# Four-layer graph network in fp32: the adjacency load is moved behind the swap and the token prefetch in the DMA queue

## The edit

In `turn`, which is run for every group of every stage, the adjacency load of a stream is issued behind its swap and its token prefetch, instead of ahead of them. Waits and sizes of all transfers stay as they are.

```diff
     def turn(i):
         for s in range(STREAMS):
             store_and_reload(s, i - 2)
-            adjacency(s, i)
             swap_quarters(s, i)
             tokens(s, i + 1)
+            adjacency(s, i)
```

## What the kernel has to compute

```python
h = jnp.maximum(_layernorm(x, axis=-1), 0.0)
x = x + _L0_gnn_ref(h, adj, ...)        # two inner layers: exp(u) * adj, normalised, times h_lin
h = jnp.maximum(_layernorm(x, axis=-1), 0.0)
x = x + _L1_gnn_ref(h, adj, adj, ...)   # attention, 12 heads: adj + adj is added to the scores
h = jnp.maximum(_layernorm(x, axis=-1), 0.0)
x = x + _L2_gnn_ref(h, adj, ...)        # attention, 12 heads: adj is added to the scores
h = jnp.maximum(_layernorm(x, axis=-1), 0.0)
x = x + _L3_gnn_ref(h, adj, ...)        # two inner layers: softmax * adj, upper/diagonal/lower parts
# inside _L3: 
#   delta = a * adjacency_matrix
#   attn = delta / (jnp.sum(delta, axis=-1, keepdims=True) + 1e-10)
#   ctx = (attn * upper) @ hl + diag_a * hs + (attn * lower) @ hr
```

## Where the time went without the edit

| | before |
|---|---|
| median of 3 runs | 2776.4 us (2772.37 to 2777.54) |
| profiled execution | 2776.4 us, span 2774.6 us |
| first stage, 0 to 790 us: TensorE, VectorE, GpSimd busy | 770.52, 574.98, 204.63 us |
| attention, 790 to 1930 us: the same | 1097.30, 967.78, 653.87 us |
| last stage, 1930 to 2775 us: the same | 811.34, 639.12, 648.94 us |
| one turn of the last stage, 2223.00 to 2273.70 us: the same | 49.77, 38.94, 39.74 us |
| granted TensorE clock in the three stages | 0.99, 0.98, 1.00 |

### One profiled run, no edit

The page is one execution under the profiler, slowest core; times in us unless marked ns, Lnnn a source line. Parts: engine busy times, 40 slices in busy tenths (PEclk is TensorE's granted clock), DMA queues, the critical chain, the costliest instruction groups (busy, mean ns, idle before and its releaser), DMA issues.

```text
span 2774.6 us, 85451 instructions
## 1 busy us (share of the span) xinstructions
PE 2679.2 (97%) x33582; PEld 2470.2 (89%) x33582; DVE 2181.9 (79%) x4130; ACT 1224.4 (44%) x2007; POOL 1507.4 (54%) x2499
## 2 busy tenths in 40 slices
PE   7999999999998999999999999999999999999997
PEld 7988888888887999999989999998888888888886
DVE  5777777767768888888877888888777777777776
ACT  3343333333333454554544554554544444444453
POOL 2232222322214566666555666665787777778776
PEclk9999999999999999999999999999999999999999
DMA  5332232332323433333344333333223222132221
GB/s 166 103 101 93 78 110 70 97 96 76 112 65 114 147 123 123 120 121 123 113 131 141 123 123 120 121 121 127 73 81 94 70 91 89 63 103 78 74 90 41
DMA packets 224451, 284.59 MB, mean 103 GB/s; under 512 B 18256, under 2 KB 203984, under 8 KB 224336
## 3 DMA queue, kind: packets, MB, share of 16 engines
q1 hardware_dynamic: 224336, 282.96, 32.2%
HBM read 182.62 MB, written 100.27 MB: 102 GB/s over the span
## 4 chain that ended last, share of the span: by engine, by line
PE 36%; issue 24%; POOL 19%; DVE 14%; ACT 2%; DMA 2%; SPq 1%; POOLq 0%; DVEq 0%; ACTq 0%
PE ps L373 26%; POOL wide L1610 8%; PE ps L1435 3%; PE ps L1417 3%; PE ps L1450 2%; POOL wide L1595 2%; DVE heads L1308 2%; DVE wide L1299 2%; DVE heads L1322 2%; POOL wide L1599 2%; DVE heads L1316 2%; POOL small L722 1%; POOL rstd L1629 1%; DVE wide L1332 1%; POOL x_rstd L1573 1%
## 5 line engine op out<-in xcount | busy, mean ns | idle before, releaser
L373 PE MATMUL ps<-w_hi,split 128*128 128x384 f32 x4608 | 1270.5, 345 | 23.5 <-ACT split L1673 15.3
L373 PEld LDWEIGHTS ps<-w_hi,split 128*128 128x128 f32 x4608 | 849.3, 191 | 51.7 <-ACT split L1673 15.7
L373 PE MATMUL ps<-split,w_hi 128*128 128x256 f32 x4608 | 862.5, 283 | 14.1 <-DVE w_lo L450 10.5
L373 PE MATMUL ps<-w_lo,split 128*128 128x384 f32 x2304 | 787.5, 342 | 0.0
L373 PEld LDWEIGHTS ps<-split,w_hi 128*128 128x128 f32 x4608 | 720.7, 189 | 31.7 <-ACT w_hi L439 10.7
L373 PE MATMUL ps<-split,w_lo 128*128 128x256 f32 x2304 | 584.2, 282 | 0.0
L373 PEld LDWEIGHTS ps<-split,w_lo 128*128 128x128 f32 x2304 | 435.3, 189 | 17.3 <-issue 17.3
L373 PEld LDWEIGHTS ps<-w_lo,split 128*128 128x128 f32 x2304 | 438.9, 191 | 1.3 <-issue 1.2
L731 POOL TENSOR_TENSOR rstd<-mv,pos_half 128x2 f32<-128x2 f32 x64 | 59.0, 921 | 568.9 <-DVE mv L926 568.9
L1187 POOL TENSOR_TENSOR wide<-wide 128x192 f32<-128x192 f32 x256 | 213.6, 864 | 241.7 <-ACT wide L1253 241.7
L1610 POOL TENSOR_TENSOR wide<-wide,row 128x192 f32<-128x192 f32 x512 | 322.7, 664 | 36.3 <-ACT wide L1686 36.1
(11 more groups left out here) (145 smaller groups left out, 4413.2 us busy)
## 6 DMA issues: line engine op xcount, KB each, us to landing
bounce<-xin SPq DMA_DIRECT2D x127, 384.0 KB, 3.2
wide<-bounce SPq DMA_DIRECT2D x508, 96.0 KB, 2.2
x_after<-wide SPq DMA_DIRECT2D x96, 384.0 KB, 2.5
wide<-x_after SPq DMA_DIRECT2D x96, 384.0 KB, 3.3
xin<-x_after SPq DMA_DIRECT2D x190, 192.0 KB
xin<-in_x SPq DMA_DIRECT2D x66, 192.0 KB
wide<-in_x SPq DMA_DIRECT2D x32, 384.0 KB, 4.6
out<-wide SPq DMA_DIRECT2D x32, 384.0 KB, 2.8
```

The source lines that it names most:

```text
L373: mm = nc.tensor.matmul(out, t if tokens_stay else w, w if tokens_stay else t, start=(k == 0), stop=(k == len(pairs) - 1))
```

## A guess before measuring

The prediction took TensorE to bound the kernel, busy for 49.77 of 50.70 us of a last-stage turn. Only the last stage added time: 2776.4 + 3 (16 turns x 0.2 us) = 2779 us, range 2772 to 2793.

## Measured

The kernel now needs 1.2% more time.

| | before | after |
|---|---|---|
| median of 4 runs | 2775.18 us (2772.37 to 2777.54) | 2807.08 us (2806.8 to 2807.78) |
| ratio, 95% interval | | 1.0115 (1.0098 to 1.0134): slower by 1.15% |
| span of the profiled execution | 2774.6 us | 2809.2 us |
| one turn of the last stage | 50.70 us | 52.20 us |
| TensorE busy in that turn | 49.77 us | 49.97 us |

The kernel became 31.9 us slower (the median before now takes in a fourth run). TensorE, VectorE, ScalarE and GpSimd run the same instructions in the same order; only the DMA queue differs.

The account below looks back on a forecast made before the run.

Parts of the forecast that it names:

- where to look: Last stage: TensorE bounds; stream 1's adjacency copy on GpSimd comes 1.1 us late, VectorE waits for the power, 0.2 us a turn.
- the strongest to the other side: Last stage: load lands after 5 us or more, VectorE's adds slip past TensorE's aggregation start, 1 us a turn, 2792 us.
- the landing: Last stage, stream 1's load behind the tokens: issued near 2253.7, estimated to land near 3.5 us later, at about 2257.2.
- what comes through to TensorE: Last stage: GpSimd's power 1.1 us late, VectorE has little room; 0.2 us a turn reaches TensorE, 16 x 0.2 = 3 us.
- stream 0 was left out of the sum: Last stage: only stream 1's load was costed; no term was given for stream 0's load.
- the entry of the last stage: Start of the last stage: no term of its own; the last stage was costed as 16 turns at 0.2 us.
- 0 for the first stage and for steady attention turns: First stage: some 20 us of slack, 0. Attention stages: later stream's load lands in 3 us, leaving 3 us, 0.

## Afterwards

### Why the prediction was wrong

The change was forecast to leave the time at about 2779 us, within 0.2%, with 2772 to 2793 us as the range. The kernel took 2807.08 us against 2775.18 us, ratio 1.0115 (1.0098 to 1.0134).

**The cause of the outcome.** In the last stage the adjacency load reaches GpSimd late. GpSimd works in a fixed order and stands before its adjacency copy in both streams of every turn, 3.86 and 3.84 us in one turn, and what stands behind the copy comes late: row adds, and the power (the step that makes 1/standard deviation for a norm). Two of these delays reach TensorE, which is busy for 49.77 of 50.70 us and has nothing to catch up with: 0.89 us before one aggregation and 0.42 us before another. The turn grows from 50.70 to 52.20 us. The clock is not the cause: it was granted at 1.00 in both turns. With the move made in the last stage's own turns alone, the kernel took 2800.43 against 2777.25 us, ratio 1.0074 (1.0057 to 1.0091): about 20 us by the ratio (0.0074 x 2777) and 23.2 by the medians, of the 32. With it in the first three stages' turns alone it took 2787.44 against 2776.18 us, ratio 1.0031 (1.0016 to 1.0045), about 9 us by the ratio and 11.3 by the medians. Most of that also lies in the last stage, because the turns of the third stage issue the loads of its first two groups per stream: from a store near 1920 us, just before the last stage starts, to the last store that kernel took 858.87 us against 850.94 us before.

**Right: where to look.** The prediction named TensorE as the bound, the last stage as the place, stream 1's late copy as the mechanism, and VectorE's wait for the power as the way to TensorE. The way it gave as the strongest to the other side (VectorE's adds slip past TensorE's start of the aggregation) is one of the two that happened. It was priced at 1 us a turn and 2792 us; the turn lost 1.5 us, as a second way, through stream 0, came on top.

**Wrong: the landing, the mis-sized term.** The prediction gave stream 1's load 3.5 us from issue to landing, on the ground that no store goes ahead of it any more. The loads took 5.4 to 6.8 us, median 6.1. In the kernel before, the very load that was costed had landed after 7.0 us, behind the other stream's tokens, a store and a reload; the 3.1 us that was near the estimate belongs to stream 0's, with a store and a reload ahead alone. By these runs it matters what stands ahead of a load, whichever way it moves: with the tokens' 384 KB directly ahead it landed after 6.1 us, with the load moved in front of the tokens, still behind the swap, after 2.2 us, and that kernel took 2777.7 against 2776.18 us, ratio 1.0002 (0.9991 to 1.0013). So it is the last step, from ahead of the tokens to behind them, that costs: 1.7 us in issue (the load leaves 3.64 instead of 1.94 us behind the first transfer of the swap's reading back) and 3.9 us in landing. The Trainium skill, page "DMA: Bandwidth & Descriptors", section "Queues, rings and completion order", states that each DMA engine consumes the descriptors of a ring in their order. The landing times of this case fit that: the same load from the same source takes 2.2 or 6.1 us by what is queued before it.

**Wrong: what comes through to TensorE.** The prediction let 0.2 us a turn through, from a GpSimd that is 1.1 us late with the power VectorE needs. With only stream 1's load late the turn took 52.10 us, so 1.4 us came through: GpSimd waited 5.83 us for it, where the sum had 3.7 us (2253.5 to 2257.2), and VectorE stood 3.19 us for the power behind it. The steps from the copy to the end of the power were a little longer too, 1.71 us in the kernel before (2253.48 to 2255.19) against 1.4 in the sum.

**Wrong: stream 0 was left out of the sum.** Its copy started 13.8 us after its load left in the kernel before:

```profile
2225.32 0.35 SPq L493 DMA_DIRECT2D adjin<-in_adj  x1
...
2239.16 0.47 POOL L1585 TENSOR_TENSOR small<-adjin,ones 128x128 f32<-128x128 f32 x1
```

The new place took 11.2 us of that (the load leaves 12.55 instead of 1.32 us behind the stream's store), and the landing needs 6.4 us. With only stream 0's load late the kernel took 2796.98 against 2777.25 us, ratio 1.0057 (1.0037 to 1.0078), the turn 51.84 us, and TensorE's new wait was for GpSimd's row adds alone. The two do not add, 1.14 and 1.40 us a turn alone and 1.47 together, since after the first stall GpSimd and TensorE come later to the place where the second load is needed.

**Wrong: the entry of the last stage was left out.** Only steady turns were costed. The loads of its groups 0 and 1 come through the turns of the stage before; GpSimd then waits 5.21, 3.58 and 5.90 us for them, and 7.9 us are lost between there and the last store.

**Right: 0 for the first stage and for steady attention turns, the second by luck.** From 100 to 780 us GpSimd waited for no adjacency load, before or after. An attention turn took 33.25 us after the change (1038.28 to 1071.53) and 33.26 before (1031.30 to 1064.56), and GpSimd waited for no load from 1000 to 1300 us. But the prediction counted on a landing of 3 us with 3 us to spare, and put the load down to the later stream. It is stream 0's: its reader is the second of the two copies in the row below, and the first reads a load that was issued a half turn earlier. After the change:

```profile
1032.58 0.37 SPq L493 DMA_DIRECT2D adjin<-in_adj  x1
...
1038.05 0.89 POOL L1161 TENSOR_TENSOR bias<-adjin,bias_factor 128x128 f32<-128x128 f32 x2
```

The load landed after 5.4 us, where such loads took 2.7 before, and its reader started at 1038.5, 5.9 us after its issue: 0.5 us to spare. The landing was mis-sized here as in the last stage, and only just cost nothing.

**Not the cause: contention.** One more load of the same size in the new place, which nobody reads, left the kernel at 2778.27 against 2777.25 us, ratio 1.0006 (0.9996 to 1.0017). The transfer does its neighbours no harm that shows in the time; only its reader is hurt.

**Open.** Whether a few us are lost at the entries to the attention stages: GpSimd waits there up to 15.8 us for the load, against 5.8 us before, but single executions scatter by up to 8 us at that point, with and without the change.

### What to carry to other kernels

Before a load is moved back in a queue, take for each of its readers the time from the present issue to the read, subtract the new position, and take the landing from a load that has the same kind of transfers ahead of it, not from one in another place: here loads of one size landed after 2.2 to 7.0 us. Do it for every stream, for every stage and for the first and last turns too. Where the bounding engine has under 1 us of idle time in a turn, a stall of an in-order helper engine beyond its own idle stretch must be followed to the next instruction of the bounding engine that needs it, rather than taken as mostly absorbed.

### What the runs showed of the hardware

A 128 KB load landed 2.0 to 2.3 us after its issue with 384 KB of swapped quarters issued just ahead of it, and 5.4 to 6.8 us after with 384 KB of tokens ahead. In both cases it left 0.2 to 0.3 us behind the issue of the last of them, with the same bytes directly ahead; the tokens had the swapped quarters ahead of them in turn. In the kernel before, such a load landed after 3.1 us behind a store and a reload, and after 7.0 us with tokens ahead of these. Why the tokens hold it so much longer was not tried. A load of 128 KB in a place where nobody waits for it cost nothing although it raised the last stage's traffic: 0.06% with an interval that includes zero.
